# First attention: scores handled bank by bank, with one exp for each head

**Profiler page.** The page is one execution under the profiler, slowest core; times in us unless marked ns, Lnnn a source line. Parts: engine busy times, 40 slices in busy tenths (PEclk is TensorE's granted clock), DMA queues, the critical chain, the costliest instruction groups (busy, mean ns, idle before and its releaser), DMA issues.

```text
span 1716.4 us, 23484 instructions
## 1 busy us (share of the span) xinstructions
PE 1455.2 (85%) x7932; PEld 1107.0 (64%) x7932; DVE 1150.2 (67%) x2348; ACT 752.5 (44%) x1172; POOL 386.2 (23%) x255
## 2 busy tenths in 40 slices
PE   6888877999998799877879998998997976888555
PEld 6676766888877688865335555655655864778523
DVE  4688868656666588723665757656645656899786
ACT  1222234222222344422987986876872103323284
POOL 1244435322221355410010000000000001555302
PEclk9899988999998899989899999999998998999876
DMA  7421201000000200040000000000000010000001
GB/s 241 148 72 37 69 19 80 1 1 0 0 0 1 73 1 0 0 177 0 1 1 1 1 1 1 0 1 1 1 1 1 1 53 1 1 0 0 1 0 49
DMA packets 33380, 44.47 MB, mean 26 GB/s; under 512 B 11779, under 2 KB 29317, under 8 KB 30742
## 3 DMA queue, kind: packets, MB, share of 16 engines
q1 hardware_dynamic: 33302, 43.44, 7.7%
HBM read 41.34 MB, written 2.10 MB: 25 GB/s over the span
## 4 chain that ended last, share of the span: by engine, by line
PE 40%; issue 24%; DVE 22%; ACT 7%; POOL 5%; DVEq 1%; POOLq 0%; DMA 0%; ACTq 0%; SPq 0%
PE psum L272 7%; PE psum L274 6%; PE psum L273 6%; PE psum L1643 4%; PE psum L1692 4%; POOL f_h_lo L1202 3%; PE psum L1622 3%; DVE a_sm L734 2%; DVE a_sc L715 2%; PE psum L646 2%; PE psum L486 2%; PE psum L478 1%; PE psum L628 1%; ACT a_ring L1733 1%; ACT a_pr L813 1%
## 5 line engine op out<-in xcount | busy, mean ns | idle before, releaser
L1740 ACT ACTIVATE a_ring<-a_fT,a_txt 128x512 f32<-128x512 f32 x306 | 194.2, 712 | 2.8 <-PE psum L1643 2.8
L1923 DVE TENSOR_SCALAR a_ring<-a_fT,a_txt 128x512 f32<-128x512 f32 x310 | 128.7, 482 | 86.6 <-PE psum L1643 86.3
L1733 ACT ACTIVATE a_ring<-a_ring 128x2048 f32<-128x2048 f32 (+1 forms) x80 | 146.9, 1854 | 33.2 <-DVE a_ring L1923 32.8
L1643 PE MATMUL psum<-a_ring,a_wide 128*32 128x512 f32 x1232 | 153.6, 602 | 8.3 <-ACT a_ring L1733 5.8
L784 ACT ACTIVATE a_pT<-psum 128x512 fp32r<-128x512 f32 (+1 forms) x144 | 65.7, 490 | 210.9 <-PE psum L628 210.8
L834 POOL TENSOR_TENSOR a_pr<-a_pr,a_rs 128x1232 f32<-128x1232 f32 x48 | 108.0, 2250 | 167.4 <-DVE a_rs L738 167.4
L1789 POOL TENSOR_TENSOR rstd<-ve,mhalf 128x4 f32<-128x4 f32 x12 | 13.0, 1084 | 550.8 <-DVE ve L1878 550.8
L839 POOL TENSOR_TENSOR a_sc<-a_sc,a_mx 128x1232 f32<-128x1232 f32 x48 | 108.7, 2264 | 63.1 <-DVE a_mx L718 55.9
L1692 PE MATMUL psum<-f_wd,m_h 128*128 128x256 f32 x512 | 121.0, 379 | 0.3 <-DVE x L2003 0.2
L272 PE MATMUL psum<-a_A,a_lnT 128*128 (+2 forms) x288 | 116.6, 405 | 4.9 <-DVE a_lnT_lo L729 4.8
L272 PE MATMUL psum<-a_VO,a_pT 128*128 (+1 forms) x320 | 94.6, 296 | 30.4 <-DVE a_pT_lo L682 29.7
(11 more groups left out here) (316 smaller groups left out, 3682.8 us busy)
## 6 DMA issues: line engine op xcount, KB each, us to landing
a_fs<-in_fside SPq DMA_DIRECT2D x8, 1232.0 KB, 6.4
a_mk<-in_mask SPq DMA_DIRECT2D x4, 616.0 KB, 8.5
a_wk<-in_a_Wk SPq DMA_DIRECT2D x2, 1024.0 KB, 4.9
a_wv<-in_a_Wv SPq DMA_DIRECT2D x2, 1024.0 KB, 7.0
a_wqT<-in_a_WqT SPq DMA_DIRECT2D x2, 1024.0 KB, 9.0
a_wo<-in_a_Wo SPq DMA_DIRECT2D x2, 1024.0 KB, 10.8
x<-in_x SPq DMA_DIRECT2D x2, 1024.0 KB, 13.6
f_wg<-in_f_wg SPq DMA_DIRECT2D x1, 2048.0 KB, 8.3
```

Of the source, the lines that this page charges most:

```text
L1643: ins = eng.matmul(bank(RHO)[32 * q:32 * q + 32], wide[:, e, 31 - r:63 - r], ring[i % RING][:, q, :], start=k == 0, stop=r == last and e = ...
L1733: eng.activation(to[:, 0:len(ts), :], to[:, 0:len(ts), :], ACT.Tanh).then_inc(tanh_done, 1)
L1740: ins = eng.activation(to[:, q, :], fT[c % 2][:, e, :], ACT.Tanh, bias=txt[:, e, col:col + 1])
L1923: ins = eng.tensor_scalar(ring[i % RING][:, q, :], fT[c % 2][:, e, :], txt[:, e, col:col + 1], None, ALU.add)
```

**Timings so far.**

| | before |
|---|---|
| median of three runs | 1720.79 us |
| the profiled execution | 1718.23 us |
| its span in the trace | 1716.4 us |
| TensorE busy | 1455.2 us (85%) |
| VectorE busy | 1150.2 us (67%) |
| ScalarE busy | 752.5 us (44%) |
| GpSimd busy | 386.2 us (23%) |
| first and last product with factors begin (L707) | 58.3 us, 233.6 us |

**Computes.**

```python
def _L0_xattn_ref(queries, keys, values, attention_weights, attention_mask, Wq, bq, Wk, bk, Wv, bv, Wo, bo):
    ...
    att = jnp.einsum('bhqd,bhkd->bhqk', q, k) / jnp.sqrt(jnp.float32(D_K))
    att = att * attention_weights
    att = jnp.where(attention_mask, -jnp.inf, att)
    att = jax.nn.softmax(att, axis=-1)
    out = jnp.einsum('bhqk,bhkd->bhqd', att, v)
    out = out.transpose(0, 2, 1, 3).reshape(b_s, nq, H * D_V)
    return out @ Wo + bo
...
x = x + _L0_xattn_ref(_layernorm(x, axis=-1), ctx_1024, ctx_1024, fside_Bx16xSxS2_0, mask_Bx16xSxS2_bk1, ...)
```

**Modification.** The factor on the scores is made negative in the fold, so that a minimum takes the place of the maximum, and exp is taken of minus the score plus the minimum, with the minimum as the bias of the instruction. VectorE follows each bank's product with the addition of an f32 mask and the minimum of the bank's heads. GpSimd makes the f32 mask of a tile from the bytes and no longer subtracts. ScalarE makes 16 exps of 77 columns for each tile, one round earlier in its code than the single exp before; those of the first six heads also give the sums, and VectorE sums the ten others, now at the start of its round. GpSimd's loop over the tiles is unrolled for this layer. Below, hunks that only name semaphores and counters are left out.

```diff
@@ -49,7 +49,7 @@
         self.split_out = split_out
         self.name, self.dims, self.biased, self.fside, self.mask_value = name, dims, biased, fside, mask_value
         self.hd = dims // H
-        self.scale = float(self.hd) ** -0.5
+        self.scale = float(self.hd) ** -0.5 * (-1.0 if fside else 1.0)
         self.nm = dims // P
         self.g = P // self.hd
         self.seg = self.g * S2
...
@@ -59,10 +59,11 @@
 
     for t in range(lead):
         body(t, t % step)
-    with eng.Fori(0, (n - lead) // step) as i:
-        for u in range(step):
-            body(i * step + (lead + u), (lead + u) % step)
-    for t in range(n, n + lead):
+    if n > lead:
+        with eng.Fori(0, (n - lead) // step) as i:
+            for u in range(step):
+                body(i * step + (lead + u), (lead + u) % step)
+    for t in range(n, n + min(lead, 6)):
         body(t, t % step)
 
 
...
@@ -553,11 +555,14 @@
                 pT_lo = [M(n + f"pT_lo{i}", [P, NR, P], F32R) for i in range(2)]
             else:
                 pT = [M2(n + f"pT{i}", [P, NR, P]) for i in range(2)]
+            if L.fside:
+                mf = [M(n + f"mf{i}", [P, HK]) for i in range(2)]
             mx = M(n + "mx", [P, 2, H])
             sm = M(n + "sm", [P, 2, H])
             rs = M(n + "rs", [P, 2, H])
 
-            NSC = 2 if L.fside else 1
+            NSC = 6 if L.fside else 1
+            SUMMED = BANKS[1][1]
 
             def of_bank(g):
 
...
@@ -684,6 +689,18 @@
                             ins = eng.tensor_tensor(pT_lo[i][0:lastrows, NR - 1, :], psum[0:lastrows, o + P:o + 2 * P],
                                                     pT[i][0:lastrows, NR - 1, :].bitcast(F32), ALU.subtract)
                         ins.then_inc(s["pT_lo_taken"], 1)
+                    def sum_of_exps():
+                        if not live(t, 4, NT):
+                            return
+                        T, i = t - 4, u
+                        h0 = SUMMED if L.fside else 0
+                        eng.wait_ge(s["exp_done"], T0 + T + 1)
+                        eng.tensor_reduce(sm[:, i, h0:H], pr[i][:, h0 * S2:HK].rearrange("p (h k) -> p h k", k=S2), AX, ALU.add).then_inc(s["sum_steps"], 1)
+                        eng.wait_ge(s["sum_steps"], 2 * (T0 + T) + 1)
+                        if has_before(T, 2):
+                            eng.wait_ge(s["probs_done"], T0 + T - 1)
+                        eng.reciprocal(rs[:, i, :], sm[:, i, :]).then_inc(s["sum_steps"], 1)
+
                     def of_scores(g):
 
                         if not live(t, 3, NT):
...
@@ -708,15 +725,20 @@
                         elif L.mask_value is not None:
                             ins = eng.tensor_tensor(v[:, h0:h1, :], of_bank(g), ma3[:, bass.ds(T, 1), :].broadcast_to([P, h1 - h0, S2]), ALU.add)
                         ins.then_inc(s["sc_freed"], 1)
-                        if g == 2:
+                        if L.fside:
+                            part = slice(h0 * S2, h1 * S2)
+                            if g == 0:
+                                eng.wait_ge(s["mask_made"], T + 1)
+                            eng.wait_ge(s["sc_freed"], 3 * (T0 + T) + g + 1)
+                            eng.tensor_tensor(sc[i][:, part], sc[i][:, part], mf[i][:, part], ALU.add).then_inc(s["sc_steps"], 1)
+                            eng.wait_ge(s["sc_steps"], SC0 + NSC * T + 2 * g + 1)
+                            eng.tensor_reduce(mx[:, i, h0:h1], v[:, h0:h1, :], AX, ALU.min).then_inc(s["sc_steps"], 1)
+                        elif g == 2:
                             eng.wait_ge(s["sc_freed"], 3 * (T0 + T) + 3)
-                            if L.fside:
-                                eng.wait_ge(s["masks_loaded"], 16 * (T // CT + 1))
-                                eng.scalar_tensor_tensor(out=v, in0=of_tile(mk, T, 0, H, CT), scalar=L.mask_value, in1=v,
-                                                         op0=ALU.mult, op1=ALU.add).then_inc(s["sc_steps"], 1)
-                                eng.wait_ge(s["sc_steps"], SC0 + NSC * T + 1)
                             eng.tensor_reduce(mx[:, i, :], v, AX, ALU.max).then_inc(s["sc_steps"], 1)
 
+                    if L.fside:
+                        sum_of_exps()
                     of_scores(0)
                     low(0)
                     low(1)
...
@@ -728,14 +750,8 @@
                             eng.wait_ge(s["sc_ready"], 3 * (T0 + T - 1))
                         eng.tensor_tensor(lnT_lo[i][:].rearrange("p a n -> p (a n)"), bank(7, 0, KT * P),
                                           lnT[i][:].rearrange("p a n -> p (a n)").bitcast(F32), ALU.subtract).then_inc(s["lnT_lo_taken"], 1)
-                    if live(t, 4, NT):
-                        T, i = t - 4, u
-                        eng.wait_ge(s["exp_done"], T0 + T + 1)
-                        eng.tensor_reduce(sm[:, i, :], pr[i][:, 0:HK].rearrange("p (h k) -> p h k", k=S2), AX, ALU.add).then_inc(s["sum_steps"], 1)
-                        eng.wait_ge(s["sum_steps"], 2 * (T0 + T) + 1)
-                        if has_before(T, 2):
-                            eng.wait_ge(s["probs_done"], T0 + T - 1)
-                        eng.reciprocal(rs[:, i, :], sm[:, i, :]).then_inc(s["sum_steps"], 1)
+                    if not L.fside:
+                        sum_of_exps()
                     low(2)
                     of_scores(2)
                     if live(t, 6, NT):
...
@@ -795,24 +811,46 @@
                             eng.wait_ge(s["exp_done"], T0 + T - 1)
                         eng.wait_ge(s["sc_ready"], 3 * (T0 + T) + g + 1)
                         eng.activation(sc[i][:, h0 * S2:h1 * S2], psum[:, o:o + (h1 - h0) * S2], ACT.Copy).then_inc(s["sc_freed"], 1)
+                    def exps(g):
+
+                        if not L.fside or not live(t, 1, NT):
+                            return
+                        T, i = t - 1, 1 - u
+                        o, h0, h1 = BANKS[g]
+                        if g == 0 and has_before(T, 2):
+                            eng.wait_ge(s["pT_ready"], 3 * (T0 + T - 1))
+                            eng.wait_ge(s["sum_steps"], 2 * (T0 + T - 1))
+                        eng.wait_ge(s["sc_steps"], SC0 + NSC * T + 2 * g + 2)
+                        for k in range(h0, h1):
+                            at = slice(k * S2, (k + 1) * S2)
+                            if k < SUMMED:
+                                ins = eng.activation(pr[i][:, at], sc[i][:, at], ACT.Exp, bias=mx[:, i, k:k + 1], scale=-1.0, accum_out=sm[:, i, k:k + 1])
+                            else:
+                                ins = eng.activation(pr[i][:, at], sc[i][:, at], ACT.Exp, bias=mx[:, i, k:k + 1], scale=-1.0)
+                        if g == 2:
+                            ins.then_inc(s["exp_done"], 1)
+
                     take_scores(0)
                     take_pT(0)
                     take_pT(1)
                     take_scores(1)
+                    exps(0)
                     if live(t, 0, NT):
                         T, i = t, u
                         eng.wait_ge(s["lnT_ready"], T0 + T + 1)
                         if has_before(T, 2):
                             eng.wait_ge(s["sc_ready"], 3 * (T0 + T - 1))
                         eng.activation(lnT[i][:].rearrange("p a n -> p (a n)"), bank(7, 0, KT * P), ACT.Copy).then_inc(s["lnT_taken"], 1)
-                    if live(t, 2, NT):
+                    exps(1)
+                    if not L.fside and live(t, 2, NT):
                         T, i = t - 2, u
-                        eng.wait_ge(s["shifted"], T0 + T + 1)
+                        eng.wait_ge(s["shifted"], SH0 + T + 1)
                         if has_before(T, 2):
                             eng.wait_ge(s["pT_ready"], 3 * (T0 + T - 1))
                         eng.activation(pr[i][:, 0:HK], sc[i][:], ACT.Exp).then_inc(s["exp_done"], 1)
                     take_pT(2)
                     take_scores(2)
+                    exps(2)
                 pipeline(eng, NT, 6, 2, body)
             parts["scalar"].append(act_main)
 
...
@@ -827,12 +865,18 @@
                     eng.tensor_scalar(ma3[:], mk3[:], L.mask_value, 1.0, ALU.mult, ALU.mult).then_inc(s["mask_added"], 1)
 
                 def body(t, u):
+                    if L.fside and live(t, 2, NT):
+                        T, i = t - 2, u
+                        eng.wait_ge(s["masks_loaded"], 16 * (T // CT + 1))
+                        if has_before(T, 2):
+                            eng.wait_ge(s["sc_steps"], SC0 + NSC * (T - 1))
+                        eng.tensor_scalar(mf[i][:].rearrange("p (h k) -> p h k", k=S2), of_tile(mk, T, 0, H, CT), -L.mask_value, 1.0, ALU.mult, ALU.mult).then_inc(s["mask_made"], 1)
                     if live(t, 4, NT):
                         T, i = t - 4, u
                         v = pr[i][:, 0:HK].rearrange("p (h k) -> p h k", k=S2)
                         eng.wait_ge(s["sum_steps"], 2 * (T0 + T) + 2)
```

(10 more changed lines are left out.)

**After the run.** Run time stayed within half a per cent, up by 0.27%.

The changed kernel takes 1725.76 us, the median of ten runs, and the kernel before 1720.14 us beside it. The ratio is 1.0027, with a 95% interval of 1.0016 to 1.0039: slower by about 5 us, where 21 us less were forecast. The profiled execution has a span of 1725.9 us. One of the ten runs took 5189.04 us; the ratio leaves it out, and without it the median is 1725.42 us.

What follows compares the result with a forecast made beforehand. The prediction took VectorE and TensorE together to bound the first attention. It summed 13 us from a faster pace over 15 tile steps, about 6 us of drain and perhaps 2 us of filling to about 21 us: 1700 us, range 1687 to 1714.

Steps and rivals of the forecast that it cites:

- ScalarE has room: First attention: sixteen exps of 77 elements cost ScalarE at most about 4.5 us a tile, against over 8 us idle.
- the strongest way to the other side: Exps before the copies of turned rows hold TensorE up; with VectorE's saving unused, about 1732 us; slower had chance 0.10.
- one extra microsecond of waiting: Size of TensorE's hold-up per tile in the forecast's slower case, which gave about 1732 us.
- within 0.3%: Forecast case that the whole kernel's time stays within 0.3%, chance 0.08.
- VectorE's work falls by 0.7 us a tile: First attention: 10.1 to some 9.4 us; sums save 0.54, mask pass 0.4, four more instructions give back about 0.2.
- The three additions: VectorE's f32 mask additions, replacing a 2.25 to 2.69 us mask pass: estimated 2.0 us with contention, saving 0.4 us.
- The pace of 11.3 us: First attention before the change: time per tile, read from one mask instruction to the next.
- the forecast 0.9 us: First attention loop: pace falls by 0.9 us a tile to 10.4 us, 13 us over 15 tile steps.
- Eight us from the drain and the filling: First attention's ends: about 6 us off the drain by working in banks, perhaps 2 us from filling the pipeline.

**Why the prediction was wrong.**

The forecast was 1700 us, 21 us faster; the kernel took 1725.76 us, about 5 us slower. The main cause, measured: in the changed kernel ScalarE copies the third group of turned (transposed) probabilities only after twelve of the new exps, and TensorE stands for about 2 us a tile before the product that needs this copy. With the same instructions and only the copies placed ahead of the exps, the kernel takes 1707.69 us and not 1725.76 us, a ratio to the kernel before of 0.9932 against 1.0027. With its exps behind the copies the change is worth 12 us, and its time lies inside the forecast range of 1687 to 1714 us; the place of the exps costs 16 us (the difference of the two ratios, each beside the kernel before). Not all of that is waiting: from 98 to 186 us TensorE's granted clock is 0.90 in the changed kernel and 0.96 with the copies first, and the same work keeps it busy for about 10.4 and 9.6 us a tile. Against the kernel before (clock 0.93, about 9.9 us a tile) TensorE's idle time a tile is the same, 2.1 us; the wait for ScalarE's copy has taken the place of the wait for VectorE's normalised rows, and the 0.3 to 0.5 us a tile by which the loop is slower lies in TensorE's busy time (roughly, since the trace of the kernel before has some 3% fewer TensorE records a tile). Why the granted clock differs between the three kernels no run shows.

**"ScalarE has room."** This is the step that failed. The forecast counted ScalarE's work (4.55 us busy of 22 us before, at most 4.5 us a tile more) against its idle time and put nothing into the sum for where the exps stand. The size was no problem: ScalarE is busy for 11.24 us of 22 us. Its place was. ScalarE runs its instructions in the order of the code, as its rows in the timelines stand. Before, its single exp waited only once (1.2 us) in the stretch from 76 to 230 us: the maxima had been subtracted a round earlier. Now the exps of a bank stand in the round in which the bank is made, and they have two things to wait for: VectorE's minimum, and TensorE's turning of the third group of an older tile, since there are only two buffers of probabilities. So a ring closes: turning, six exps, the copy of the normalised rows, six exps, the copy of the turned rows, the last product, the next scores, the next turning. In the changed kernel it closes so in 8 of 13 rounds of that stretch; in the other 5 the exps wait for VectorE instead, and TensorE waits for the copy all the same. In one round TensorE turned at 179.12 us, the copy came at 183.54 us, TensorE's product at 184.09 us and the next turning at 190.43 us. Work taken off ScalarE in that ring counts too: with VectorE making the sums that six of the exps had given, ScalarE's first six exps took 0.56 us less and the kernel was 6 us faster; other waits changed in that run as well, so this is no price of the ring.

The forecast named just this as the strongest way to the other side, and put it at 1732 us with "one extra microsecond of waiting"; it came out at 1725.76 us. The 1732 us is not worked out: 15 steps of one microsecond give 1736 us, or 1728 us with the forecast's 8 us for drain and filling taken off. The outcome lies on the line between two of its cases, "within 0.3%" (0.08) and slower (0.10); both together had 0.18. The diff shows without any run that the copy stands behind two groups of exps, and that the first of them waits for `pT_ready` of the tile whose rows are turned in the same round. Those two facts together close the ring.

**VectorE's work falls by 0.7 us a tile.** Right in size: over 154 us of the loop VectorE was busy for 0.88 of the time before and for 0.79 after, which at 12.06 and 12.38 us a tile is 10.6 and 9.8 us. But the terms were wrong. The three additions were put at 2.0 us with contention and took 3.25 us in one tile and 3.80 us in the one before it. What made up for it was a term that was left out: the normalisation of x on VectorE took 1.66 us beside GpSimd's subtraction (the row at 181.93 us) and takes 0.40 us now that the subtraction is gone, 1.26 us a tile less.

```profile
181.93 1.66 DVE L755 TENSOR_SCALAR a_lnx<-x,mv,rstd 128x255 f32 x1
```

This is from the timeline of the kernel before; the row that answers to it in the timeline of the kernel after:

```profile
184.82 0.40 DVE L771 TENSOR_SCALAR a_lnx<-x,mv,rstd 128x255 f32 x1
```

**Another cause that looks likely: the stall of the addition.** The addition of the mask for the first bank takes 2.13 us beside GpSimd's multiplication and 0.64 us without. With the multiplication cut to one head (the other 15 left out) it was gone, and the kernel took 1723.47 us, a ratio of 1.0020, not to be told from the changed kernel. With the copies first, the same cut took the kernel from 1707.69 us to 1680.66 us. A cost that lies in parallel to the ring was worth about 1 us while the ring was closed, and 26 us when it was open (about 6 of them, as an estimate, from TensorE's granted clock, which rose from 0.96 to 1.00). The Trainium skill, in SBUF — State Buffer, section Who interferes with whom, says that a VectorE instruction with two SBUF inputs contends with a GpSimd instruction that reads SBUF, and that a reduction never does on this chip. The trace agrees: the additions, with both inputs in SBUF, stretch from 0.64 us to between 2.0 and 2.7 us in the loop, while the products, with one input in PSUM, take 0.64 us during such a multiplication, and the minima of six heads take 0.63 us beside it too. What starts first counts: with the copies first, one addition began 0.14 us before the multiplication and kept its 0.64 us, and the multiplication took 2.61 us in place of 2.25 us.

```profile
196.89 0.64 DVE L733 TENSOR_TENSOR a_sc<-a_sc,a_mf 128x462 f32<-128x462 f32 x1
197.03 2.61 POOL L881 TENSOR_TENSOR a_pr<-a_pr,a_rs 128x1232 f32<-128x1232 f32 x1
```

**The pace of 11.3 us.** It was read from two neighbouring tiles, and the rounds alternate: the average over ten tiles before was 12.06 us. This made VectorE look nearer to the bound than it was. Without the ring the pace did fall by about as much as the forecast 0.9 us: to 11.00 us a tile with the copies first, 1.1 us below the kernel before. In part that is luck, since TensorE's granted clock was higher too (0.96 against 0.93).

**Eight us from the drain and the filling.** 1.9 us came from the drain (23.0 us against 24.9 us from the last tile's first product to the next layer), and nothing from the filling: the fourth tile began at 87.97 us, where it had begun at 87.96 us. The subtraction and the full-width passes are gone from the drain, but what is left of it is TensorE's work on the last two tiles, and the last exps wait again for a turning (2.66 us at 240.99 us):

```profile
240.99 0.36 ACT L827 ACTIVATE a_pr<-a_sc,a_mx 128x77 f32<-128x77 f32 x1 [2.66 <-PE psum L633]
```

**What to carry to other kernels.**

When work is moved to an engine that has idle time, it is not enough to ask whether it fits; ask what stands behind it in that engine's order, who waits for that, and what the new instructions themselves wait for. Copies that free another engine go ahead of long work that only the next round needs. And follow the waits for the reuse of a buffer too: with two buffers, a step that is taken one round earlier can wait for the reader of the round that is still running.

**What the runs showed of the hardware.**

An exp of 77 columns lasts 0.34 us in its row, but six in a row without an accumulator read take 1.59 us from the first start to the last end, so they start 0.25 us apart; the rows overlap. With the accumulator read (0.19 us), which gives the sum, they start 0.345 us apart, so a read costs about 0.09 us of pace. The Trainium skill, in ScalarE: Activation LUTs, section Rules for kernel authors, gives a budget of about 0.3 us for an activation and 0.83 ns for each element, which as an estimate is 0.36 us here. It fits the single row and not the pace.

A mask conversion of 1232 bytes to f32 on GpSimd took 1.22 us, and its multiplication of 1232 f32 took 2.25 us.

Beside a GpSimd operation on 1232 f32 columns, VectorE's addition of two operands in SBUF, where it began after that operation, took 1.4 to 2.0 us more than its 0.64 us, and its normalisation of x, with one such operand, 1.66 us in place of 0.40 us. What the multiplication costs the whole kernel is shown by one pair of runs, 26 us over 16 tiles with the copies first. A part of those 26 us is the multiplication's own time in the drain and before TensorE's turning, and a part is the granted clock; the first was not separated, and the second is only estimated, at 6 us.
